# Scatter stage of a graph network on one core: eight tiles summed instead of nine, VectorE's work in shorter pieces, the last two tiles' products moved

## The chip, the cores and the metric

The kernel runs on one core of a Trainium2 chip. The metric is the device time of one execution in microseconds, the median of three runs. The profile is of one more execution, seen by the hardware profiler; its times are read in microseconds from the start of its span.

## What is computed

Four graph layers over 3125 nodes with 64 features and 103125 edges (the reference pads none, the kernel pads them to 103680). The change lies in the first layer, which gathers the messages of the edges at their source nodes. Cut to what matters:

```python
row, col = (edge_index[0], edge_index[1])          # src, dst; dst is sorted
cdiff = jnp.abs(curvature[row] - curvature[col])[:, None]
gate = jax.nn.sigmoid(cdiff * W_curv[:, 0] + b_curv)
msg = x[col] * gate
summed = jax.ops.segment_sum(msg, row, num_segments=N)
cnt = jax.ops.segment_sum(jnp.ones((msg.shape[0], 1), msg.dtype), row, num_segments=N)
mean = summed / jnp.maximum(cnt, 1.0)
```

The second layer needs `segment_sum(edge_attr, src)` of the 64 edge features too. Both sums and the count are made in one pass over the edges, the scatter stage.

## The kernel before

The scatter stage takes the edges in 30 chunks (`NCH`) of 27 tiles (`TC`) of 128 edges, an edge to a partition. For each edge a row of 129 numbers is made: 64 gated features, 64 edge features, a one. In each chunk the first 18 tiles (`SENT`) are **scattered**: TensorE adds up the rows of a tile that have the same source (fp32 product of `same` and `rows`, line 1118, called a pair since it is two passes), ScalarE copies the sums out of PSUM (line 845), and GpSimd issues an indirect DMA that adds them to one of four tables in HBM (line 1172), table number `at % NT` with `at` counting over two chunks. The last 9 tiles (`SUMMED`) are **summed** on chip: VectorE makes a one-hot of each tile against the first 3072 nodes (`node_hot`, line 893, called hot 0 to hot 8; two buffers, `HOTS`), and TensorE multiplies it with three bf16 parts of the rows (`node_products`, line 1100; 18 products of 512 columns for a tile) into six PSUM banks that stay for the whole stage. The last 53 nodes and the counts have their own small one-hots (`extra_hots`, lines 902 and 904) and products (`extras`, lines 1085 and 1090).

Each chunk also needs, ahead of its rows: the curvature of the source nodes (VectorE's `find` makes one-hots on lines 935 and 940, TensorE looks them up on line 1077, 81 narrow products, ScalarE holds them on line 853, VectorE picks on lines 967 and 968), the equality tiles (`compare`, line 948), the count of earlier equals (`count`, line 959), the filled-in features (`fill_lines`, line 987), the gate (`gate_arguments`, line 999, ScalarE's sigmoid, `gated`, line 1009), and the three bf16 parts (`leave_rest`, line 919, ScalarE's copies on lines 834 and 836, `low_part`, line 926).

All engines run their own instructions in the order in which they are written, and wait on semaphores. VectorE's order in `step(i)` is: hot 3 of chunk i-1, the rows' indices, fill, hot 4, gate arguments, hot 5, `find(i+1)`, hot 6, half of `compare(i+1)`, hot 7, the other half, hot 8, `gated(i)`, `extra_hots`, `leave_rest`, hot 0 of chunk i, `low_part`, half of `count(i+1)`, hot 1, the other half, hot 2, `add_extra`, `curvature(i+1)`. A hot waits until TensorE has used the one two before it. TensorE's order is: `look_up(i+1)`, `extras(i)` (which wait for `extra_hots` and `low_part`), six products, then 18 times a pair and three products, then the rest of the products of all nine tiles. SyncE loads the tile sources when `compare` is done, the edge rows when the pairs are done. On VectorE, TensorE and ScalarE two chunks are one turn of a hardware loop; the first and the last two steps stand outside.

```python
pe.wait_ge(split_made, c * 2 + 2)        # line 1087: low parts of this chunk
dve.wait_ge(sum_hot_used, c * SUMMED + (i + 1))   # line 892: hot i-2 used
```

## Time and profile before

| what | value |
|---|---|
| median of three runs | 6561.32 us (6558.0 to 6570.38) |
| profiled execution | 6561.49 us, span 6559.7 us |
| TensorE, VectorE, GpSimd, ScalarE busy over the span | 87%, 82%, 69%, 42% |
| scatter stage | from about 190 to 1541 us |
| mean granted TensorE clock | 0.921 |

The shares are averages over stages with different limits. Busy time of TensorE counts modelled ends that overlap, so for a price the distance between the starts of neighbours is used, not the duration. An idle time in brackets at the end of a row stands before the instruction, with what ended it; "issue" is time in which the engine waited for nothing that the profile shows.

### The profile page before, as it was taken

The page shows a single profiled execution, that of the slowest core. Times are in us where ns is not written, and L with a number is a line of the kernel's source. Part 1 is how long each engine was busy: PE and PEld are TensorE (multiplying, and loading weights), DVE is VectorE, ACT ScalarE, POOL GpSimd, SP SyncE. Part 2 cuts the span into 40 slices and gives each one's busy share as a digit, 9 for nine tenths or more (in the row PEclk, how much of TensorE's full clock was granted, in tenths as well). Part 3 has the DMA queues.
Part 4 walks back from the last instruction along what each step waited for, and adds up shares of the span by engine and source line. Part 5 has one row for each costly group of instructions (what it writes and reads, how often), then busy time and mean ns, then how long its engine had stood idle before and what let it go on. Part 6 is the DMA issues. An engine that isn't in the chain of part 4 may idle for free. (4 is left out here: it accounts for less than half of the span.)

```text
span 6559.7 us, 163897 instructions
## 1 busy us (share of the span) xinstructions
PE 5716.5 (87%) x63149; PEld 4163.2 (63%) x63149; DVE 5353.5 (82%) x10132; ACT 2749.4 (42%) x2184; POOL 4495.7 (69%) x3877
## 2 busy tenths in 40 slices
PE   1899999995799988999799997999889996699995
PEld 0455555552677766777577775777667775455554
DVE  4888888883599978999699996999789996766663
ACT  0333333331255554555355553555445553233331
POOL 3678887883377766777577775777667773477771
PEclk7999999997799988999799997999889997789886
DMA  8655555553133332333233332333323332122220
GB/s 291 111 95 100 97 101 100 93 85 73 47 117 115 119 109 81 116 125 117 77 115 117 115 120 74 115 117 123 103 80 126 117 115 73 41 80 75 77 80 24
DMA packets 393044, 664.69 MB, mean 101 GB/s; under 512 B 203832, under 2 KB 274275, under 8 KB 372120
## 3 DMA queue, kind: packets, MB, share of 16 engines
q0 software_dynamic: 185408, 160.08, 14.5%
q1 hardware_dynamic: 181092, 206.03, 11.5%
q10 hardware_dynamic: 26382, 296.81, 11.2%
q8 instruction: 55, 0.90, 0.1%
q14 instruction: 107, 0.88, 0.0%
HBM read 290.85 MB, written 371.77 MB: 101 GB/s over the span
## 5 line engine op out<-in xcount | busy, mean ns | idle before, releaser
L241 POOL DMA_INDIRECT sage_edges_got<-h_rows,all_index x2550 | 2603.4, 1021 | 1080.0 <-issue 1077.2
L299 PE MATMUL sage_edges_ps_feat<-sage_edges_hots,all_parts 125*64 125x320 bf16 x45000 | 3123.2, 300 | 186.9 <-DVE sage_edges_hots L263 178.4
L299 PEld LDWEIGHTS sage_edges_ps_feat<-sage_edges_hots,all_parts 125*64 125x64 bf16 x45000 | 2566.2, 110 | 725.8 <-DVE sage_edges_hots L263 263.3
L263 DVE TENSOR_SCALAR sage_edges_hots<-all_picked_src,all_node_id 125x1280 bf16<-125x1280 f16 x3750 | 1881.5, 566 | 118.0 <-PE sage_edges_ps_feat L299 58.6
L1172 POOL DMA_INDIRECT table<-scatter_sums,scatter_to_row x540 | 1101.2, 2039 | 307.0 <-ACT scatter_sums L845 170.4
L1100 PE MATMUL scatter_ps_node<-scatter_sum_hots,scatter_row_parts 128*128 128x512 bf16 x4860 | 1155.3, 381 | 38.3 <-DVE scatter_sum_hots L893 38.3
L1383 ACT ACTIVATE sage_edges_both<-sage_run_max 128x1728 f32<-128x1728 f32 x150 | 497.1, 3314 | 709.4 <-DVE sage_run_max L1415 705.0
L241 POOL DMA_INDIRECT last_edges_got<-h_rows,all_index x570 | 575.1, 1009 | 316.0 <-issue 297.5
L1100 PEld LDWEIGHTS scatter_ps_node<-scatter_sum_hots,scatter_row_parts 128*128 128x128 bf16 x4860 | 473.5, 98 | 496.2 <-DVE scatter_sum_hots L893 52.6
L1386 ACT ACTIVATE sage_edges_both<-sage_run_sum 128x1728 f32<-128x1728 f32 x150 | 495.9, 3306 | 504.7 <-DVE sage_run_sum L1415 504.7
L1415 DVE TENSOR_TENSOR_SCAN sage_run_max<-sage_edges_mask_max,sage_edges_ps_work 128x1792 f32<-128x1792 bf16 x150 | 583.0, 3887 | 5.2
L1415 DVE TENSOR_TENSOR_SCAN sage_run_sum<-sage_edges_mask_sum,sage_edges_ps_work 128x1792 f32<-128x1792 bf16 x150 | 583.0, 3887 | 5.1
L275 PE MATMUL last_edges_ps_feat<-last_edges_hots,all_parts 125*64 125x512 bf16 x4500 | 562.3, 414 | 27.1 <-DVE last_edges_hots L263 27.1
L263 DVE TENSOR_SCALAR last_edges_hots<-all_picked_src,all_node_id 125x1024 bf16<-125x1024 f16 x750 | 339.8, 491 | 172.6 <-PE last_edges_ps_feat L275 165.2
L275 PEld LDWEIGHTS last_edges_ps_feat<-last_edges_hots,all_parts 125*64 125x64 bf16 x4500 | 270.2, 120 | 298.6 <-issue 64.1
L893 DVE TENSOR_SCALAR scatter_sum_hots<-scatter_col_id,all_src_c 128x3072 bf16<-128x3072 f16 x270 | 278.8, 1033 | 170.7 <-PE scatter_ps_node L1100 131.0
L1377 ACT ACTIVATE sage_edges_ps_work<-sage_edges_got 128x1088 f32<-128x1088 f32 x150 | 314.8, 2099 | 145.9 <-DMA sage_edges_got<-h_rows,all_index 145.9
L1370 ACT ACTIVATE sage_edges_mask_max<-all_keep_big 128x1792 bf16 (+1 forms) x150 | 254.7, 1698 | 109.2 <-ACT sage_edges_both L1386 109.1
L845 ACT ACTIVATE scatter_sums<-scatter_ps_mixed 128x129 f32<-128x129 f32 x540 | 150.7, 279 | 330.8 <-PE scatter_ps_mixed L1118 330.8
L1118 PEld LDWEIGHTS scatter_ps_mixed<-scatter_rows,scatter_same 128*128 128x128 f32 x1080 | 204.3, 191 | 85.5 <-issue 11.6
L1372 ACT ACTIVATE sage_edges_mask_sum<-all_keep 128x1792 bf16 (+1 forms) x150 | 252.2, 1682 | 0.0
L1478 POOL DMA_INDIRECT sage_agg<-scan_rows,all_end_row x125 | 133.8, 1070 | 158.6 <-POOLq L1348 122.1
(353 smaller groups left out, 4593.5 us busy)
## 6 DMA issues: line engine op xcount, KB each, us to landing
scan_rows<-sage_edges_both ACTq DMA_DIRECT2D x150, 1728.0 KB
all_picked_src<-by_tile SPq DMA_DIRECT2D x180, 320.0 KB
sage_edges_got<-h_rows,all_index POOLq DMA_INDIRECT x2550
first_rows<-prep_zero SPq DMA_DIRECT2D x30, 877.5 KB
scatter_filled<-first_rows SPq DMA_DIRECT2D x30, 877.5 KB
scatter_rows<-in_edge SPq DMA_DIRECT2D x30, 864.0 KB, 6.1
sum_rows<-last_edges_both ACTq DMA_DIRECT2D x30, 864.0 KB
scatter_tile_hi<-hi_by_tile SPq DMA_DIRECT2D x30, 843.8 KB
```

What stands on the lines that cost most here:

```text
L241: pool.indirect_dma_start(got[:, k, i, :], None, rows, bass.IndirectOffsetOnAxis(ap=index[:, k, i:i + 1], axis=0)).then_inc(self.gathered[ ...
L263: nc.vector.tensor_scalar(hots[:, (k * NA + a) % RING, :], tile_src[0:NB, k, PICKED - self.xt:PICKED, :].rearrange("b t e -> b (t e)"), no ...
L275: ins = nc.tensor.matmul(ps_feat[side * D:(side + 1) * D, 0:SIDE_LAST * P], parts[:, a, s, :], hots[:, (k * NA + a) % RING, at:at + SIDE_L ...
L299: return nc.tensor.matmul(ps_feat[side * D:(side + 1) * D, q, 0:SPAN], parts[:, a, s, :], hots[:, (k * NA + a) % RING, at:at + SPAN], star ...
L893: v.tensor_scalar(sum_hots[:, (k * SUMMED + i) % HOTS, :], col_id[:, 0:FULL * 512], src_c[:, bass.ds(c * TC + (SENT + i), 1)], None, ALU.i ...
L1100: ins = nc.tensor.matmul(ps_node[:, p, :], row_parts[:, k, i, s, :], sum_hots[:, (k * SUMMED + i) % HOTS, p * 512:(p + 1) * 512], start=Fa ...
L1172: pool.indirect_dma_start(tables[at % NT], bass.IndirectOffsetOnAxis(ap=to_row[:, k, i:i + 1], axis=0), sums[:, k, i, :], None, compute_op ...
L1370: nc.scalar.activation(mm3, bc(keep_big[:, bass.ds(i, 1), :], [P, D, W1]), ACT.Copy).then_inc(masks, 1)
L1377: nc.scalar.activation(in3[:, :, 1:1 + source_rows.tp], got[:, k, :, :].rearrange("p t f -> p f t"), ACT.Copy).then_inc(source_rows.used[k ...
L1383: nc.scalar.activation(both[:, :, 0:D].rearrange("p t f -> p f t"), max3[:, :, 1:W1], ACT.Copy).then_inc(rows_ready, 1)
L1386: nc.scalar.activation(both[:, :, D:2 * D].rearrange("p t f -> p f t"), sum3[:, :, 1:W1], ACT.Copy).then_inc(rows_ready, 1)
L1415: v.tensor_tensor_scan(out[:], mask[:], turned, 0.0, keeps, joins).then_inc(scanned, 1)
```

## The change

`SUMMED` goes from 9 to 8, so `SENT` from 18 to 19. TensorE's products of tiles 6 and 7 of a chunk (`LATE = 2`) are issued in the next step, between `look_up` and `extras`. VectorE's `node_hot`, `extra_hots`, `leave_rest`, `low_part`, the second one-hot of `find` and both instructions of `curvature` are cut into pieces. GpSimd's waits for the tables are counted for each table, as 38 issues in two chunks aren't a multiple of four.

```diff
-SUMMED = 9
+SUMMED = 8
+LATE = 2
 SENT = TC - SUMMED
...
 PIECE = 9
+SHORT = 3
+PAIR = 2
...
                         dve.wait_ge(sum_hot_used, c * SUMMED + (i + 1))
-                        v.tensor_scalar(sum_hots[:, (k * SUMMED + i) % HOTS, :], col_id[:, 0:FULL * 512],
-                                        src_c[:, bass.ds(c * TC + (SENT + i), 1)], None,
-                                        ALU.is_equal).then_inc(sum_hot_made, 1)
+                        for n0, n in pieces(FULL * 512, FULL * 256):
+                            ins = v.tensor_scalar(sum_hots[:, (k * SUMMED + i) % HOTS, n0:n0 + n], col_id[:, n0:n0 + n],
+                                                  src_c[:, bass.ds(c * TC + (SENT + i), 1)], None, ALU.is_equal)
+                        ins.then_inc(sum_hot_made, 1)
...
-                        at = bass.ds(c * TC + SENT, SUMMED)
-                        v.tensor_tensor(rest_hot[:], bc(col_id[:, FULL * 512:N].unsqueeze(1), [P, SUMMED, REST]),
-                                        bc(src_c[:, at].unsqueeze(2), [P, SUMMED, REST]), ALU.is_equal).then_inc(extra_made, 1)
...
+                        for t0, n in pieces(SUMMED, 2 * SHORT):
+                            at = bass.ds(c * TC + (SENT + t0), n)
+                            ins = v.tensor_tensor(rest_hot[:, t0:t0 + n, :],
...
+                        for t0, n in pieces(SUMMED, SHORT):
+                            at = bass.ds(c * TC + (SENT + t0), n)
+                            ins = v.tensor_tensor(hot_hi[:, t0:t0 + n, :], bc(count_h[:].unsqueeze(1), [P, n, NB]),
...
-                        for t0, n in pieces(SUMMED, GR):
+                        for t0, n in pieces(SUMMED, PAIR):
...
-                        link(v.tensor_tensor(hot_lo[:, k, :, :], bc(count_h[:, 0:NA].unsqueeze(1), [P, TC, NA]),
...
+                        for t0, n in pieces(TC, PIECE):
+                            ins = v.tensor_tensor(hot_lo[:, k, t0:t0 + n, :], bc(count_h[:, 0:NA].unsqueeze(1), [P, n, NA]),
...
-                        link(v.tensor_tensor(picked[:], picked[:], hot_lo[:, k, :, :], ALU.mult))
-                        v.tensor_reduce(curv_src[:, k, :], picked[:], AX, ALU.add).then_inc(pick_used, 1)
+                        for t0, n in pieces(TC, PIECE):
+                            ins = v.tensor_tensor(picked[:, t0:t0 + n, :], picked[:, t0:t0 + n, :],
+                                                  hot_lo[:, k, t0:t0 + n, :], ALU.mult)
+                        link(ins)
+                        for t0, n in pieces(TC, PIECE):
+                            ins = v.tensor_reduce(curv_src[:, k, t0:t0 + n], picked[:, t0:t0 + n, :], AX, ALU.add)
+                        ins.then_inc(pick_used, 1)
...
                         def before_hot(j):
-                            if not first:
+                            if not first and j < SUMMED:
                                 node_hot(i - 1, 1 - k, j)
...
-                        node_products(c, k, 12 + SENT * 3, SUMMED * 3 * FULL)
+                        node_products(c, k, 12 + SENT * 3, (SUMMED - LATE) * 3 * FULL)
+
+                    def late_products(c, k):
+
+                        node_products(c, k, (SUMMED - LATE) * 3 * FULL, SUMMED * 3 * FULL)
...
                         if not last:
                             look_up(i + 1)
+                        if not first:
+                            late_products(i - 1, 1 - k)
                         extras(i, k)
...
                     step(NCH - 1, 1, NCH // 2 - 1, last=True)
+                    late_products(NCH - 1, 1)
...
+                    turns = [len(range(i, 2 * SENT, NT)) for i in range(NT)]
...
-                                pool.wait_ge(table_done[at % NT], g * (16 * 2 * SENT // NT) + 16 * (at // NT + 1))
+                                pool.wait_ge(table_done[at % NT], g * (16 * turns[at % NT]) + 16 * (at // NT + 1))
```

TensorE in the loop, from the last tile of a chunk to the leftover products of the next. `scatter_ps_node` is the sum over the first 3072 nodes, `scatter_turned_hot` the look-up's one-hot, `scatter_hot_hi` and `scatter_rest_hot` those of the counts and of the leftover nodes. Before:

```order
L1100 MATMUL scatter_ps_node<-scatter_sum_hots,scatter_row_parts 128x512 x18
L1128 REGISTER_ALU
L1073 REGISTER_ALU
L1077 MATMUL scatter_ps_mixed<-all_curv_part,scatter_turned_hot 128x25 x81
L1083 ISA
L1085 MATMUL scatter_ps_mixed<-scatter_hot_lo,scatter_hot_hi 125x25 x9
L1090 MATMUL scatter_ps_mixed<-scatter_rest_hot,scatter_row_parts 128x53 x27
```

The same place in the changed kernel (line 1118 is its `node_products`, 1095 its look-up, 1103 and 1108 its extras):

```order
L1118 MATMUL scatter_ps_node<-scatter_sum_hots,scatter_row_parts 128x512 x18
L1150 REGISTER_ALU
L1091 REGISTER_ALU
L1095 MATMUL scatter_ps_mixed<-all_curv_part,scatter_turned_hot 128x25 x81
L1117 REGISTER_ALU
L1118 MATMUL scatter_ps_node<-scatter_sum_hots,scatter_row_parts 128x512 x18
L1117 REGISTER_ALU
L1118 MATMUL scatter_ps_node<-scatter_sum_hots,scatter_row_parts 128x512 x18
L1101 ISA
L1103 MATMUL scatter_ps_mixed<-scatter_hot_lo,scatter_hot_hi 125x25 x8
L1108 MATMUL scatter_ps_mixed<-scatter_rest_hot,scatter_row_parts 128x53 x24
```

Thirty-six products now stand between the look-up and the extras; before, nothing did.

VectorE from hot 8 to the low parts, the stretch that TensorE's leftover products wait for. Before:

```order
L893 TENSOR_SCALAR scatter_sum_hots<-scatter_col_id,all_src_c 128x3072
L1009 TENSOR_TENSOR scatter_rows<-scatter_gate,scatter_fill_out 128x3x64 x9
L902 ISA
L902 TENSOR_TENSOR scatter_rest_hot<-scatter_col_id,all_src_c 128x477
L904 ISA
L904 TENSOR_TENSOR scatter_hot_hi<-all_count_h,all_src_hi 128x1125
L916 ISA
L919 TENSOR_TENSOR scatter_rows<-scatter_rows,scatter_row_parts 128x3x128 x3
```

The same place in the changed kernel, whose line 961 is the last compare:

```order
L961 TENSOR_SCALAR scatter_same<-scatter_tile_src,all_src_c 128x128
L1027 TENSOR_TENSOR scatter_rows<-scatter_gate,scatter_fill_out 128x3x64 x2
L1027 TENSOR_TENSOR scatter_rows<-scatter_gate,scatter_fill_out 128x2x64
L1027 TENSOR_TENSOR scatter_rows<-scatter_gate,scatter_fill_out 128x3x64 x6
L1027 TENSOR_TENSOR scatter_rows<-scatter_gate,scatter_fill_out 128x64
L907 ISA
L907 TENSOR_TENSOR scatter_rest_hot<-scatter_col_id,all_src_c 128x318
L907 ISA
L907 TENSOR_TENSOR scatter_rest_hot<-scatter_col_id,all_src_c 128x106
```

No hot stands ahead of the gated rows any more, and the one-hots behind them come in smaller instructions.

## Rows read from the trace of the kernel before

**Rows 1.** Windows, the stage: us, busy us (count) by engine, PEclk, DMA share, GB/s.
```profile
190.00:1530.00 1340.00, 1276.46 (x9227) 729.62 (x9228) 1151.30 (x3761) 450.66 (x815) 1092.00 (x535) 0.99 0.56 94
```

**Rows 2.** Single lines: duration ns min/median/max, first and last start; last row landing.
```profile
L1090 PE MATMUL scatter_ps_mixed<-scatter_rest_hot,scatter_row_parts x810: 185/186/228, 192.7 to 1502.4; 128*128 128x53 bf16 x162
...
L1172 POOL DMA_INDIRECT table<-scatter_sums,scatter_to_row x540: 1545/1759/8892, 198.1 to 1539.1; - x180
...
DMA to landing us min/median/max: 3.2/4.0/14.3
```

**Rows 3.** Timeline of VectorE, rest to gated rows: start, us, line, names, xcount, idle before.
```profile
701.10 1.02 DVE L893 TENSOR_SCALAR scatter_sum_hots<-scatter_col_id,all_src_c 128x3072 bf16<-128x3072 f16 x1 [2.31 <-PE scatter_ps_node L1100]
...
714.14 1.01 DVE L893 TENSOR_SCALAR scatter_sum_hots<-scatter_col_id,all_src_c 128x3072 bf16<-128x3072 f16 x1
715.07 1.37 DVE L935 TENSOR_SCALAR scatter_turned_hot<-scatter_tile_hi,all_lane 125x1152 bf16<-125x1152 f16 x3
716.36 0.85 DVE L940 TENSOR_TENSOR scatter_hot_lo<-all_count_h,all_src_lo 128x675 bf16<-128x675 bf16 x1
...
721.17 1.88 DVE L948 TENSOR_SCALAR scatter_same<-scatter_tile_src,all_src_c 128x128 f32<-128x128 f16 x9
...
723.30 1.02 DVE L893 TENSOR_SCALAR scatter_sum_hots<-scatter_col_id,all_src_c 128x3072 bf16<-128x3072 f16 x1 [0.25 <-PE scatter_ps_node L1100]
```

**Rows 4.** Timeline of VectorE, one-hots to the next chunk's hot 3.
```profile
728.02 0.68 DVE L902 TENSOR_TENSOR scatter_rest_hot<-scatter_col_id,all_src_c 128x477 bf16<-128x477 f16 x1
728.58 1.36 DVE L904 TENSOR_TENSOR scatter_hot_hi<-all_count_h,all_src_hi 128x1125 bf16<-128x1125 bf16 x1
729.82 1.52 DVE L919 TENSOR_TENSOR scatter_rows<-scatter_rows,scatter_row_parts 128x384 f32<-128x384 f32 x3
...
732.58 1.50 DVE L926 TENSOR_TENSOR scatter_row_parts<-scatter_rows,scatter_row_parts 128x384 bf16<-128x384 f32 x3 [0.30 <-ACT scatter_row_parts L836]
...
741.30 0.85 DVE L967 TENSOR_TENSOR scatter_picked<-scatter_picked,scatter_hot_lo 128x675 f32<-128x675 f32 x1
742.19 0.86 DVE L968 TENSOR_REDUCE scatter_curv_src<-scatter_picked 128x27 f32<-128x675 f32 x1
...
746.27 1.02 DVE L893 TENSOR_SCALAR scatter_sum_hots<-scatter_col_id,all_src_c 128x3072 bf16<-128x3072 f16 x1 [3.23 <-issue]
```

**Rows 5.** Timeline of TensorE over the same chunk.
```profile
689.87 0.88 PE L1090 MATMUL scatter_ps_mixed<-scatter_rest_hot,scatter_row_parts 128*128 128x53 bf16 x27 [0.73 <-DVE scatter_row_parts L926]
...
715.21 15.71 PE L1100 MATMUL scatter_ps_node<-scatter_sum_hots,scatter_row_parts 128*128 128x512 bf16 x72 [0.83 <-DVE scatter_sum_hots L893]
...
730.76 2.19 PE L1077 MATMUL scatter_ps_mixed<-all_curv_part,scatter_turned_hot 125*128 125x25 bf16 x81
...
734.13 0.87 PE L1090 MATMUL scatter_ps_mixed<-scatter_rest_hot,scatter_row_parts 128*128 128x53 bf16 x27 [0.65 <-DVE scatter_row_parts L926]
734.84 1.46 PE L1100 MATMUL scatter_ps_node<-scatter_sum_hots,scatter_row_parts 128*128 128x512 bf16 x6
```

**Rows 6.** Timeline of TensorE, the last chunk.
```profile
1501.70 0.88 PE L1090 MATMUL scatter_ps_mixed<-scatter_rest_hot,scatter_row_parts 128*128 128x53 bf16 x27 [2.87 <-DVE scatter_row_parts L926]
...
1518.70 22.82 PE L1100 MATMUL scatter_ps_node<-scatter_sum_hots,scatter_row_parts 128*128 128x512 bf16 x105
```

**Rows 7.** Timeline of GpSimd in the chunk of rows 3 to 5.
```profile
693.60 1.62 POOL L1172 DMA_INDIRECT table<-scatter_sums,scatter_to_row  x1 [0.78 <-ACT scatter_sums L845]
...
713.86 2.69 POOL L1172 DMA_INDIRECT table<-scatter_sums,scatter_to_row  x1 [0.30 <-issue]
...
724.86 8.85 POOL L1172 DMA_INDIRECT table<-scatter_sums,scatter_to_row  x1 [0.30 <-DMA table<-scatter_sums,scatter_to_row]
```

**Rows 8.** Windows and timeline of TensorE where the clock fell.
```profile
599.30:602.70 3.40, 3.40 (x25) 1.87 (x21) 3.40 (x26) 0.99 (x4) 0.00 (x0) 0.50 0.48 136
...
599.70 2.74 PE L1100 MATMUL scatter_ps_node<-scatter_sum_hots,scatter_row_parts 128*128 128x512 bf16 x6
```

More of the change, by code:

```diff
@@ L67 @@
 NGT = (NA + TG - 1) // TG
-assert CENTRE <= 2048 and 2 * NA % RING == 0 and EP >= E and TC % GR == 0 and SENT % 2 == 0 and 2 * SUMMED % HOTS == 0 and 2 * SENT % NT == 0
+assert CENTRE <= 2048 and 2 * NA % RING == 0 and EP >= E and TC % GR == 0 and 2 * SUMMED % HOTS == 0
 NEAR_GROUPS = ((0, 13), (13, NA))
@@ L924, in low_part @@
                         dve.wait_ge(split_held, c * 2 + 2)
-                        for t0, n in pieces(SUMMED, GR):
+                        for t0, n in pieces(SUMMED, PAIR):
                             ins = v.tensor_tensor(row_parts[:, k, t0:t0 + n, 2, :],
@@ L939, in find @@
                             dve.wait_ge(extra_used, c - 1)
-                        link(v.tensor_tensor(hot_lo[:, k, :, :], bc(count_h[:, 0:NA].unsqueeze(1), [P, TC, NA]),
-                                             bc(src_lo[:, bass.ds(c * TC, TC)].unsqueeze(2), [P, TC, NA]), ALU.is_equal))
+                        for t0, n in pieces(TC, PIECE):
+                            ins = v.tensor_tensor(hot_lo[:, k, t0:t0 + n, :], bc(count_h[:, 0:NA].unsqueeze(1), [P, n, NA]),
+                                                  bc(src_lo[:, bass.ds(c * TC + t0, n)].unsqueeze(2), [P, n, NA]),
+                                                  ALU.is_equal)
+                        link(ins)
                     def compare(c, k, i0, i1):
@@ L1177, in _ @@
                     for i in range(NT):
-                        pool.wait_ge(table_done[i], 16 * (1 + NCH * SENT // NT))
+                        pool.wait_ge(table_done[i], 16 * (1 + NCH // 2 * turns[i]))
         res = sb_top("res", [NB, NA, D])
```

8 lines of the change are left out of this document (6 added, 2 removed).

## The prediction, made before the changed kernel was run

> **What bounds the kernel now.** I read the stretches first: the scatter stage fills 190 to 1530 us of the 6559.7 us span, with TensorE busy 95%, VectorE 86% and GpSimd 81% of it at a granted clock of 0.99 [rows 1]. Three engines that full say little about which one sets the pace, so I read the start of the same instruction from chunk to chunk. The products of the leftover columns (line 1090, 27 a chunk) begin at 192.7 and the last of chunk 30 begins at 1502.4 [rows 2]: 29 chunks in about 1309 us, 45.1 us each. I call their first one **rest**.
>
> Then one chunk in order of time, VectorE beside TensorE, looking only at where either waits. TensorE waits twice a chunk, for VectorE both times: 0.83 us for hot 5 (the one-hot of the sixth summed tile) and 0.65 to 0.73 us for the low parts, just ahead of rest [rows 5]. VectorE waits for TensorE at hot 3, which needs tile 1 consumed: 2.31 us before 701.10 [rows 3]. These waits close a loop: rest(i) at 689.87, hot 3 at 701.10, the find (line 935) at 715.07, rest(i+1) at 734.13 [rows 3 to 5]. So C = 11.23 us (rest to hot 3), B = 13.97 us (hot 3 to find), A = 19.06 us (find to rest), sum 44.26. In every second chunk VectorE comes round its loop at hot 3: 3.23 us put down to "issue" and a start at 746.27, 12.14 us after rest [rows 4], so 45.3. TensorE's own work is full but has slack in the loop; the chain is VectorE's 33 us plus TensorE's 11. A tile of products less is therefore **not** worth its 18 products of 0.218 us (15.71 us / 72, [rows 5]), 3.9 us a chunk or 118 in all. It is worth what it takes out of A, B and C.
>
> **The change, part by part.** All prices are spacings, start to start.
>
> What pieces cost VectorE. A hot of 3072 elements occupies 0.93 us (714.14 to 715.07), the find's three of 1152 take 1.29 us, 0.43 each [rows 3]. The line through both is 0.263 ns an element plus 0.13 us fixed, so two halves of 1536 cost 0.13 more than one. For two-input compares, 477 elements take 0.56 us and 1125 take 1.24 [rows 4]: 1.05 ns an element plus 0.06 to 0.07 fixed.
>
> A, find to rest. Hot 8 is gone, from 723.05 (721.17 + 1.88) to 724.24 (723.30 + 0.94), its 0.25 us wait for tile 6 within: -1.19 [rows 3]. Hots 6 and 7 in halves +0.25. The low one-hot (675 elements) in three +0.14. A tenth compare in the second half: nine take 1.88 us, +0.21. The gated rows now in ten pieces, +0.05. Leftover and high one-hots, one tile less but more pieces, +0.03. Subtraction of the high part, 1.41 us for three of 384, becomes four of 256, -0.06. Hot 0 lies in the shadow of ScalarE's copy of the middle part, which ends the 0.30 us wait at 732.58 [rows 4]; the copy, a little over 1 us, has a ninth fewer elements and is about 0.1 shorter. Low parts -0.06. **A = 19.06 - 0.73 = 18.33.**
>
> B: three hots in halves, **+0.38**. Line 987 and 999 stay.
>
> C: 24 instead of 27 leftover products, -0.08; up to hot 3 TensorE does the same six products and pairs. In the looping chunks hot 3 comes from VectorE's own side (hot 2, curvature, 3.23 us of loop): hot 2 in halves +0.13 and the two curvature instructions, 0.89 us apart, in three pieces each +0.28 [rows 4], together +0.33.
>
> So a straight chunk goes from 44.26 to 43.83, a looping one from about 45.3 to 45.3: 14 x 0.43 + 13 x 0.02 = **-6.3 us**.
>
> The products of tiles 6 and 7 behind the look-up. Counting from rest(i): hot 5 is done at 11.15 + 14.35 = 25.5, tile 5 ends at 29.4, look-up 2.2 (2.19, [rows 5]) to 31.6, late tile 6 to 35.5, tile 7 to 39.4, the eight count products 0.6 to 40.0. Hots 6 and 7 are made by 29.1 and 32.0, in time. Hot 0, which now needs the late tile 6, is due at about 41: no wait. Behind the look-up nothing gets earlier: ScalarE takes the picked values only after the leftover products. TensorE's slack thus collects in one place: it waits from 40.0 to 43.8, **3.8 us instead of 0.7**, free in itself.
>
> The last two chunks. In the last step VectorE has no find or compare, and hots 7 and 8 waited for TensorE; rest is at 1501.70, with a TensorE wait of 2.87 us [rows 6], 44.3 after the one before. Now: tile 5 ends 29.4, hot 7 to 30.7, gated rows 3.8, extra one-hots 1.8, subtraction 1.35, copy 1.15, low parts 1.4: 40.3, so -4.0. After the last rest only products are left: 18 fewer, -3.9; one pair more, +0.2. (A pair is 0.18: 1502.4 to 1518.70 is 16.3 us for 60 products and 18 pairs, [rows 6].) Together -7.7; I keep **-7.3**, as the first chunk compares 19 tiles ahead of everything.
>
> The clock. At 599.30 to 602.70 the granted clock was 0.50, and six products took 2.74 us where 1.46 is usual [rows 5, 8]. TensorE had run only the look-up, the nine count products and a 0.7 us wait, 4.2 us without a wide product. Six of 29 chunks have that, each with 1.3 to 1.4 us on the path C. After the change the same stretch (count products, wait, leftover products) is 4.9 us and nearly all idle. No row shows how often the clock falls after that: between never (-8 us) and every chunk (+30 us). I take twice as often, since the length grows a little and the work in it shrinks: 6 x 1.35 = **+8 us**.
>
> GpSimd. 540 issues of 2039 ns [rows 2] and 0.30 us between: 42.1 us of 45.1; with 19 a chunk 44.5 us. That fits under 44.6 (the mean of my loop) plus 0.6 for the clock, but barely. An issue that starts under a long VectorE instruction ends late: 1.55 us alone, 2.69 across a hot and the find, 8.85 from the gated rows to the low parts [rows 7]. Halved hots shorten the small kind (about 0.2 us each for four a chunk). The long kind occurs in 28 of 29 chunks, in most ending at VectorE's 0.30 us wait, and goes through the three pieces of line 919 without end. I take it as it is.
>
> SyncE's loads stand where they stood, the two edge loads still released by the pairs and the compares, some 0.5 us later; they have 10 us in hand. Tables 0 and 1 are used again after two issues at the end of every second chunk, not four: an issue lands 4.0 us after its start in the median, 14.3 at most [rows 2], against 3.7 us to the second issue after it. Those last issues run under the edge loads, so I count 0.3 us in the median and some us now and then, which GpSimd's next chunk absorbs.
>
> Sum against the profiled execution (6561.5 us around a span of 6559.7; median of the runs 6561.3): 6561.5 - 6.3 - 7.3 + 8 = **6556 us**.
>
> The Trainium skill ("VectorE: DVE Perf Modes", The TRN2 errata) says that each instruction on SBUF data pays a fixed latency, 58 cycles of 0.96 GHz, and advises tiles of 512 elements or more; that speaks against this change. By its 0.06 us the 20 added pieces are an estimated 1.2 us a chunk, by my rows 1.9 (8 x 0.13 + 12 x 0.07); the trace agrees in kind, and for the wide one-input form shows double.
>
> **Rivals.**
> 1. The clock falls no oftener, or less. For it: a stretch of 4.9 us is hardly longer than 4.2. 6561.5 - 13.6 = 6548, down to 6540 if it never falls.
> 2. GpSimd becomes the bound; this ends **slower**. The long issue is released at VectorE's 0.30 us wait [rows 4, 7]. That wait shrinks: the copy is 0.1 shorter, hot 0 0.13 longer, 0.07 is left. If the issue misses it and stays through the low parts, it is 1.4 us longer: 44.5 + 1.4 + 0.3 (tables used again) = 46.2 a chunk against 45.1, 29 x 1.1 - 7.3 = +24: 6585 us. It decides from 45.4 us a chunk on. Against it: seven such cases exist already and show no longer chunk.
> The Trainium skill ("GPSIMD Engine Reference", Key points) has GpSimd contend with VectorE instructions with two SBUF inputs or in a 2-port mode; by that rule cutting them changes nothing in their sum, and the trace agrees with line 919's pieces.
> 3. The clock falls in nearly every chunk: 6578 us.
> 4. The change does what its size promises, TensorE being the bound: 118 - 29 x 0.2 us less, 6449. The waits of rows 3 to 5 speak against it.
>
> **How the numbers follow.** Forecast 0.42 (6550 to 6562, no measurable change), rival 1 0.31 (centre 6545), rival 2 0.12, rival 3 0.09, rival 4 0.02, something else 0.02 on either side. What a measurement can tell from no change is 0.2%, 13 us: below 6548 is faster, above 6574 slower. Faster 0.30: 0.24 of rival 1, rival 4, an edge of the forecast and the unknown. Slower 0.18: rival 2 and half of rival 3 with the unknown. Same is the rest, 0.52. The range leaves out rival 4, the far end of rival 2 and the best end of rival 1: 6538 to 6577; the forecast's own is 6548 to 6565.
>
> **What would show it.** Right: rest to rest 43.8 and 45.3 in turn; TensorE's wait before the leftover products 3 to 4 us; no wait for late hots; VectorE's wait at the low parts near 0.1. The clock step: count the chunks whose six products take 2.7 us. Rival 2: first issue of a chunk later than 3.7 us after rest, and chunks of 45.5 and more with GpSimd without a gap. The tail: last rest to the end of products near 36 us. Wrong: a loop that does not pass hot 3, or long issues that vanish and take something with them that I have not seen.

## The result, and the profile after

The changed kernel takes **6600.38 us** (median of 6 runs, 6590.16 to 6604.91) against 6566.16 for the kernel before in the same session: a ratio of 1.0049, 95% interval 1.0038 to 1.006. It is slower by about 34 us; forecast were 6556 us and a range up to 6577. The profiled execution is the slowest of the six, with a span of 6603.1 us. One of the twelve executions of the later run `before_fill` was in a slow state (9938.05 us at a mean granted clock of 0.638) and is left out of its median.

The stage window of the changed kernel, in the columns of [rows 1]:

```profile
190.00:1530.00 1340.00, 1175.64 (x8427) 682.04 (x8428) 1176.79 (x4368) 444.86 (x822) 1091.32 (x544) 0.94 0.58 95
```

The lines of its leftover products and of its scatters, in those of [rows 2]:

```profile
L1108 PE MATMUL scatter_ps_mixed<-scatter_rest_hot,scatter_row_parts x720: 184/223/230, 194.5 to 1544.5; 128*128 128x53 bf16 x180
...
L1198 POOL DMA_INDIRECT table<-scatter_sums,scatter_to_row x570: 1544/1580/9231, 200.0 to 1583.9; - x190
```

The granted clock of the stage fell from 0.99 to 0.94, VectorE is slightly busier, and the last leftover products start at 1544.5 where [rows 2] have 1502.4. These 42 us are about what the spans differ by (43.4), so the loss is in this stage. The median scatter issue fell from 1759 to 1580 ns, as halving was to bring. But the longest issue of a chunk grew, from 6.7 to 7.6 us in the mean, and took back most of what the short ones had given.

TensorE's timeline ahead of and behind rest, the place of [rows 5]:

```profile
739.54 2.19 PE L1095 MATMUL scatter_ps_mixed<-all_curv_part,scatter_turned_hot 125*128 125x25 bf16 x81
741.58 7.93 PE L1118 MATMUL scatter_ps_node<-scatter_sum_hots,scatter_row_parts 128*128 128x512 bf16 x36
749.87 0.63 PE L1103 MATMUL scatter_ps_mixed<-scatter_hot_lo,scatter_hot_hi 128*125 128x25 bf16 x8 [0.36 <-DVE scatter_hot_hi L913]
753.84 1.26 PE L1108 MATMUL scatter_ps_mixed<-scatter_rest_hot,scatter_row_parts 128*128 128x53 bf16 x24 [3.34 <-DVE scatter_row_parts L936]
754.92 2.74 PE L1118 MATMUL scatter_ps_node<-scatter_sum_hots,scatter_row_parts 128*128 128x512 bf16 x6
```

The window over the clock's fall, as in [rows 8]:

```profile
753.84:757.20 3.36, 3.36 (x30) 1.98 (x31) 3.36 (x23) 0.99 (x4) 2.75 (x3) 0.50 0.55 135
```

TensorE's slack does collect in one wait, 3.34 us in place of 0.65 to 0.73. Right behind it the granted clock is 0.50 and the six products take 2.74 us instead of 1.46. In the trace before this happens in 6 of the 27 chunks between the second and the 29th rest, in this one in **25**. In five of its chunks the clock also falls some 30 us behind rest, behind TensorE's wait for hot 5.

VectorE over the next chunk, the places of [rows 3, 4]:

```profile
761.92 1.15 DVE L897 TENSOR_SCALAR scatter_sum_hots<-scatter_col_id,all_src_c 128x1536 bf16<-128x1536 f16 x2 [2.90 <-PE scatter_ps_node L1118]
...
768.38 1.15 DVE L897 TENSOR_SCALAR scatter_sum_hots<-scatter_col_id,all_src_c 128x1536 bf16<-128x1536 f16 x2 [3.17 <-issue]
769.44 0.46 DVE L991 TENSOR_SCALAR scatter_dup<-scatter_dup 128x19 f32<-128x19 f32 x1
...
771.79 0.18 DVE L995 TENSOR_TENSOR scatter_to_row<-all_src_f,scatter_diff 128x19 int32<-128x19 f32 x1 [1.49 <-POOLq L1202]
...
783.40 1.38 DVE L897 TENSOR_SCALAR scatter_sum_hots<-scatter_col_id,all_src_c 128x1536 bf16<-128x1536 f16 x2
784.70 1.37 DVE L945 TENSOR_SCALAR scatter_turned_hot<-scatter_tile_hi,all_lane 125x1152 bf16<-125x1152 f16 x3
785.99 0.99 DVE L951 TENSOR_TENSOR scatter_hot_lo<-all_count_h,all_src_lo 128x225 bf16<-128x225 bf16 x3
```

Hot 2 starts 8.08 us after rest (753.84 to 761.92); without a fall it is 6.0. The hot at 783.40 occupies 1.30 us to the next start, not the 1.06 that my line gave for two halves. And there is a wait that my prediction nowhere has: 1.49 us at `to_row`. VectorE may overwrite a row of indices only when GpSimd has issued the fourth scatter of the chunk between (semaphore `sent`, line 1202), and GpSimd is late.

GpSimd's long issues in the same stretch:

```profile
743.24 1.55 POOL L1198 DMA_INDIRECT table<-scatter_sums,scatter_to_row  x1 [0.30 <-issue]
745.10 7.49 POOL L1198 DMA_INDIRECT table<-scatter_sums,scatter_to_row  x1 [0.30 <-issue]
...
794.42 8.15 POOL L1198 DMA_INDIRECT table<-scatter_sums,scatter_to_row  x1 [0.30 <-issue]
```

They end at 752.59 and 802.57, each 0.2 us behind the start of the low parts (752.37 and 802.35). The one in [rows 7] had ended at 733.71, 1.1 us behind it: that was a missed release as in rival 2. Such a miss occurs in 4 of the 27 chunks here, against 6 before, so it didn't become more frequent. Waits of the loop, 240 to 1501 us, as total us, times, longest; first TensorE's, then VectorE's, then GpSimd's:

```profile
PE scatter_ps_mixed L1108 <- DVE scatter_row_parts L936: 87.8, 27, 3.3
...
DVE scatter_to_row L995 <- POOLq L1202: 2.9, 2, 1.5
...
POOL table L1198 <- DMA table<-scatter_sums,scatter_to_row: 33.8, 40, 5.5
```

Per chunk (mean of the same 27, rest to rest), measured from the starts as in the prediction:

| kernel | chunk | C | B | A | falls of the clock at rest |
|---|---|---|---|---|---|
| before | 45.14 | 11.99 | 14.04 | 19.11 | 6 |
| forecast, falls in 12 | 45.1 | 12.5 | 14.35 | 18.33 | 12 |
| the change | 46.65 | 13.32 | 14.82 | 18.51 | 25 |

(The forecast's row has the prediction's A and B, and for C the mean over both kinds of chunk, 11.86, with 0.6 for the clock.) A chunk is 1.5 us longer than forecast: 0.8 of it in C, 0.5 in B, 0.2 in A.

### The profile page after: what moved, and what is told of

Read it like the earlier page. It is cut to its first block and busy times, and to the rows that moved or that the text cites. A ratio compares the mean times of both kernels' runs of the same rounds, so it can differ in the third digit from the quotient of the medians.

```text
span 6603.1 us, 163753 instructions
## 1 busy us (share of the span) xinstructions
PE 5655.9 (86%) x62549; PEld 4137.5 (63%) x62549; DVE 5395.3 (82%) x10792; ACT 2753.8 (42%) x2214; POOL 4529.9 (69%) x3907
## 5 line engine op out<-in xcount | busy, mean ns | idle before, releaser
L1198 POOL DMA_INDIRECT table<-scatter_sums,scatter_to_row x570 | 1138.9, 1998 | 314.0 <-ACT scatter_sums L848 151.7
L1118 PE MATMUL scatter_ps_node<-scatter_sum_hots,scatter_row_parts 128*128 128x512 bf16 x4320 | 1087.7, 392 | 58.5 <-DVE scatter_sum_hots L897 58.5
L1118 PEld LDWEIGHTS scatter_ps_node<-scatter_sum_hots,scatter_row_parts 128*128 128x128 bf16 x4320 | 426.5, 100 | 462.3 <-DVE scatter_sum_hots L897 76.0
L897 DVE TENSOR_SCALAR scatter_sum_hots<-scatter_col_id,all_src_c 128x1536 bf16<-128x1536 f16 x480 | 293.7, 653 | 173.7 <-PE scatter_ps_node L1118 126.1
L1136 PEld LDWEIGHTS scatter_ps_mixed<-scatter_rows,scatter_same 128*128 128x128 f32 x1140 | 224.3, 197 | 89.7 <-issue 7.7
```

The source lines that it names most:

```text
L897: ins = v.tensor_scalar(sum_hots[:, (k * SUMMED + i) % HOTS, n0:n0 + n], col_id[:, n0:n0 + n], src_c[:, bass.ds(c * TC + (SENT + i), 1)], ...
L1118: ins = nc.tensor.matmul(ps_node[:, p, :], row_parts[:, k, i, s, :], sum_hots[:, (k * SUMMED + i) % HOTS, p * 512:(p + 1) * 512], start=Fa ...
L1198: pool.indirect_dma_start(tables[at % NT], bass.IndirectOffsetOnAxis(ap=to_row[:, k, i:i + 1], axis=0), sums[:, k, i, :], None, compute_op ...
```

## The experiments

Every experiment ran beside the kernel before; ratios are against it. Its median lay between 6563.0 and 6567.2 us in these sessions, so a difference of two medians from different sessions is good to some 4 us at best; the 95% intervals of the ratios reach 6 to 12 us to either side. A trace shows one execution alone, and what follows the stage differs by up to 28 us between the profiled executions. So a price is also given by the **end of the stage**, the end of its last summing product in the trace: 1541.5 us before, 1581.4 in the change. Two causes lay open: the clock behind TensorE's longer wait, and GpSimd, loaded by a nineteenth scatter. The first three runs make a square of the two with the change; the next ones undo its other parts. "Falls at rest" are those behind the wait ahead of the leftover products. A table at the end of this section has all runs.

**fill.** Twelve products of zeros, 512 columns each, in TensorE's wait; they add nothing to the sums.

```diff
+                        for p in range(12):
+                            nc.tensor.matmul(ps_node[:, p % FULL, :], zero_h[:], bc(zero_h[:, 0:1], [P, 512]), start=False,
+                                             stop=False, skip_group_check=True)
                         pe.wait_ge(split_made, c * 2 + 2)
```

> The changed kernel with twelve more products of zeros, 512 columns each (12 x 0.218 = 2.6 us), added by TensorE to the same sums behind the count products, in the 3.3 us in which it waits for the low parts. If the half-speed stretches after that wait are what made the change slower (clock theory), they go, rest to hot 2 is 6.0 us again instead of 7 to 8.5, and the time falls from 6600 to 6545 to 6565. If GpSimd's nineteenth issue is the cause (GpSimd theory), the time stays above 6585, with the first issue of a chunk 6 to 14 us after rest. If it is the price of the pieces on VectorE, it stays too, at 6590 or more.

Measured: 6581.74 us, 1.0024 [1.0011, 1.0038], between the two expectations. No fall at rest is left, C is 11.88, the chunk 45.65. The clock is shown as a cause, worth 19 us here by the medians and 31 by the ends of the stage, but 15 us of loss against the kernel before remain. Not every fall is gone: in ten of the 27 chunks the clock now falls behind the wait for hot 5. TensorE's timeline and the window behind one such wait:

```profile
312.35 4.87 PE L1121 MATMUL scatter_ps_node<-scatter_sum_hots,scatter_row_parts 128*128 128x512 bf16 x14 [2.99 <-DVE scatter_sum_hots L897]
...
312.36:315.76 3.40, 3.40 (x9) 1.19 (x10) 3.16 (x8) 3.40 (x3) 3.10 (x2) 0.50 0.47 39
```

A is 18.95 us in these chunks and 18.43 in the others. The waits of VectorE for GpSimd grew, from 2.9 to 14.7 us in the profiled runs:

```profile
DVE scatter_to_row L995 <- POOLq L1205: 14.7, 7, 3.3
```

**light** and **light_fill.** GpSimd issues fifteen of the nineteen scatters, without and with the zero products (the output lacks the last four tiles' sums).

```diff
-                            for i in range(SENT):
+                            for i in range(SENT - 4):
                                 pool.wait_ge(sums_held, c * SENT + (i + 1))
```

> The changed kernel with GpSimd issuing only 15 of the 19 scatters of a chunk (the last four tiles are left out of the tables, so the output lacks them). GpSimd theory: the time falls below 6565, and VectorE no longer waits before its row indices. Clock theory: the clock still falls in 25 of 27 chunks and the time stays at 6580 to 6600; only the late starts of GpSimd's chunks go.

> Both edits: 15 issues a chunk and the twelve products of zeros. Clock theory: about the same as with the products of zeros alone, within 8 us. If the two causes add, it is lower than either by what the other took off. By the sum of the prediction without its clock term (rest to rest 43.8 and 45.3 in turn) it is 6548.

Measured: 6583.93 us, 1.0024 [1.0015, 1.0034], with 27 falls at rest, and 6547.11 us, 0.9968 [0.9954, 0.9982], with none there and seven behind hot 5's wait; neither has a wait at `to_row`. So with GpSimd out of the way the falls at rest cost 37 us, and with nineteen scatters 19. GpSimd's load costs 16 us beside the falls and 35 us without them. By these medians each would hide part of the other. The ends of the stage (change 1581.4, `fill` 1550.2, `light` 1566.6, `light_fill` 1534.2) say that they simply add: 31 and 32 us for the falls, 15 and 16 for GpSimd. So both are shown as causes; whether they overlap is not. That 6547 is the 6548 of the prediction's sum without its clock term is luck: the chunk is 45.06 us, where the sum had 44.6.

**s8_pieces** (late products undone, `LATE = 0`).

> The changed kernel with the products of tiles 6 and 7 put back ahead of the look-up: eight tiles summed, pieces, nothing late. TensorE then has 2.2 us of look-up, 0.6 of count products and the wait in one stretch, some 7 us without a wide product instead of 5. Clock theory: the clock falls in every chunk and stays down longer, time 6600 to 6625, slower than the change. If the late products themselves were what costs, it is faster than 6590.

Measured: 6599.03 us, 1.0049 [1.0032, 1.0066], 27 falls at rest, just below what clock theory expected. By the medians the late products are worth nothing in this company; the stage ends at 1590.0, 9 us later than in the change.

**pieces** (nine tiles summed, no late products, only the shorter pieces).

> The kernel before with VectorE's instructions in the change's pieces alone (nine tiles summed, nothing late). The prediction's prices (0.13 us for a hot in halves, 0.07 for the others) give three hots +0.38 between hot 3 and the find and +0.3 to 0.7 between the find and rest, so 45.9 to 46.2 a chunk and 6580 to 6595. The runs without falls and with fifteen issues showed 14.70 instead of 14.04 us from hot 3 to the find; by that it is 6590 to 6600. If shorter pieces let GpSimd's issues through (longest issue of a chunk under 4 us instead of 6.7), GpSimd's busy time falls from 37.0 to under 33 us a chunk, without which the pieces bought nothing.

Measured: 6637.34 us, **1.011** [1.0094, 1.0125], a chunk of 47.79 with A 19.97 and 23 falls; TensorE's wait ahead of rest is 1.55 us. So with a mean wait of 1.55 us, behind the look-up and nine count products, the clock fell in 23 chunks of 27, and the pieces are no small price: 73 us with the falls, above every expectation. They bring GpSimd's busy time down from 37.0 to 36.0 us a chunk, where under 33 was hoped for.

**s8_late** (pieces undone) and **s8_late_fill** (the same with the zero products).

> The change without its pieces: eight tiles summed, two late. Clock theory with VectorE's price of the pieces: the falls stay (over 20 of 27 chunks), rest to rest is 0.6 to 1.0 us shorter than the change's 46.65, time 6572 to 6585. If the pieces help GpSimd, this is slower than the change, above 6605, with longest issues of 9 us.

> Eight tiles summed, two late, no pieces, and the twelve products of zeros in TensorE's wait. Without falls and without the price of the pieces the loop is 43.4 to 43.9 us in straight chunks and 44.9 to 45.2 in looping ones; if GpSimd keeps up (44.5 us of issues a chunk) the time is 6535 to 6550 and beats both kernels. If GpSimd is the bound then, rest to rest is 45 to 46 in all chunks and the time 6560 to 6580.

Measured: 6580.36 us, 1.0018 [1.0007, 1.0029], and 6588.1 us, 1.0027 [1.0017, 1.0037]; the chunks are 46.61 and 46.19. The falls at rest go from 12 to none, those behind hot 5's wait stay (14 and 15), and the medians show no gain (the profiled execution of `s8_late`, 6599.31 us, is the slowest of its twelve). B is 16.4 us in both, where it is 14.15 with fifteen scatters (`whole_light_fill` below): here GpSimd sets the pace. VectorE's waits in the second:

```profile
DVE scatter_to_row L995 <- POOLq L1205: 69.1, 26, 3.9
```

In 26 chunks, 69.1 us. With whole instructions GpSimd is busy 39.6 us a chunk, with pieces 38.0. So the pieces relieve GpSimd, as they were meant to, but they don't pay: with them the change takes 6600.38 us, without them 6580.36 (1.0049 and 1.0018 of the kernel before).

**late** (nine tiles, whole instructions, only the late products) and **before_fill** (the kernel before with three zero products in its wait of 0.7 us).

> The kernel before with the products of the last two tiles behind the look-up alone. Look-up, count products and wait no longer follow one another, so TensorE has no stretch of 4.2 us without wide products: clock theory expects no falls (6 before) and 6553 to 6560, 8 us below the kernel before. If the late products hold up hots 0 and 1 and with them VectorE, it is slower than before, 6575 or more.

> The kernel before with three zero products in TensorE's wait of 0.70 us ahead of the leftover products. If its six falls of the clock belong to this wait, they go, at 1.35 us each: 8 us less, 6558. If they move to the wait for hot 5 instead, as in the run with only the late products, no gain or up to 9 us more: 6566 to 6575.

Measured: 6568.78 us, 1.0004 [0.9995, 1.0013], and 6560.76 us, 0.9996 [0.9984, 1.0009]. In neither does the clock fall at rest, and neither gains, since it falls elsewhere. Against `late`, measured beside it, `s8_late` has one summed tile less and one scatter more, and takes 12 us longer: even the part of the change that was to save work costs time. TensorE's and VectorE's timelines in `late`:

```profile
490.82 9.63 PE L1118 MATMUL scatter_ps_node<-scatter_sum_hots,scatter_row_parts 128*128 128x512 bf16 x36 [2.07 <-DVE scatter_sum_hots L897]
...
496.72 1.02 DVE L897 TENSOR_SCALAR scatter_sum_hots<-scatter_col_id,all_src_c 128x3072 bf16<-128x3072 f16 x1 [0.82 <-PE scatter_ps_node L1118]
...
500.60 1.34 DVE L897 TENSOR_SCALAR scatter_sum_hots<-scatter_col_id,all_src_c 128x3072 bf16<-128x3072 f16 x1 [1.00 <-PE scatter_ps_node L1118]
```

and the window behind that wait:

```profile
490.82:494.20 3.38, 3.38 (x9) 1.23 (x10) 3.14 (x7) 3.38 (x3) 3.08 (x2) 0.57 0.38 35
```

Behind the wait of 2.07 us for hot 5 the clock is at 0.57 for the window; the products slow down, VectorE waits twice for hot buffers, and A is 21.06 instead of 19.13. That happens in nine looping chunks of `late` and in eight of `before_fill`. A fall costs 1.93 us here, more than the 1.35 at rest. (The profiled execution of `late`, 6586.61 us, is the slowest of its twelve, so nine falls may be more than it usually has.)

**late_fill5.** As `late`, with six zero products ahead of hot 5's.

```diff
                             if s == p == 0:
+                                for z in range(6 if i in (5,) else 0):
+                                    nc.tensor.matmul(ps_node[:, z % FULL, :], zero_h[:], bc(zero_h[:, 0:1], [P, 512]),
+                                                     start=False, stop=False, skip_group_check=True)
                                 pe.wait_ge(sum_hot_made, c * SUMMED + (i + 1))
```

> The kernel before with only the late products (nine tiles summed, no pieces), and six zero products in TensorE's wait of 2.07 us for hot 5. In the run without them the clock fell to half in nine of the looping chunks right behind that wait, VectorE then waited twice for hot buffers (0.82 and 1.00 us) and the chunk took 1.93 us more: 17 us in all. If the fall belongs to that wait, it goes: 6551 us, and the late products alone are worth 15 us. If the fall only moves to another wait, 6569.

Measured: 6558.36 us, 0.9996 [0.9986, 1.0006]; 6551 was expected if the falls went. No fall in the 27 chunks, looping chunks 45.54 instead of 46.88, but the straight ones 44.81 instead of 44.33: there the zeros are in the way.

**late_fill_loop.** The same in the looping chunks alone (`i == 5 and k == 0`).

> Nine tiles summed, no pieces, late products, and six zero products ahead of hot 5 in the looping chunks alone (in both kinds they took all falls of the clock away but cost the straight chunks 0.5 us, where TensorE hardly waits there). The straight chunks return from 44.81 to 44.33: 14 times 0.5 = 7 us less than 6558, so 6551, under the kernel before by 12 to 15 us. If the clock now falls in the straight chunks at that wait, each costs up to 1.9: 6558 or more.

Measured: **6550.49 us, 0.9983** [0.9974, 0.9992], straight chunks 44.33, looping 45.44, no fall. Of the kernels whose work is whole this is the fastest: 13 us under the kernel before (5 to 17 by the interval) and 50 under the change. The profiled execution is the fastest of its eleven, 6537.64 us at a mean clock of 0.926. The slowest took 6565.15 at 0.922, so falls may be left in others. In the profiled one the stage ends at 1535.1, 6 us earlier than in the kernel before.

**index_later.** As `fill`, with the row indices moved behind the scan and hot 4.

```diff
-                        index_rows(i, k, q, link)
                         fill_lines(i, link)
                         before_hot(4)
+                        index_rows(i, k, q, link)
```

> The changed kernel with the twelve zero products in TensorE's wait, and VectorE's three row-index instructions moved from ahead of the scan of the filled lines to behind it and behind hot 4, about 5.8 us later. In the run with the zero products alone VectorE waited 14.7 us in all at this place for GpSimd's fourth issue. If that wait is lost time, it is gone and the chunk falls from 45.65 to about 45.1 us, the kernel to about 6567 us. If GpSimd is the bound and only shows at this door, the wait reappears elsewhere (for the sums, or at the row indices again), the chunk stays at 45.6 and the kernel at 6582.

Measured: 6583.85 us, 1.0036 [1.0023, 1.0048]. The wait did not go:

```profile
DVE scatter_to_row L995 <- POOLq L1205: 18.9, 9, 6.4
```

GpSimd starts its chunks 15.5 us after rest, where it was 10.0 in `fill`. The place of the wait is not the cause; GpSimd's lag grows until it meets it. (The clock falls behind hot 5's wait in thirteen chunks here.)

**hots_whole.** As `index_later`, with the one-hots of 3072 whole and only the rest in pieces.

> As the run before it, with the eight one-hots of a chunk in one instruction of 3072 again and everything else in pieces. If the half one-hots are the greater part of the price of the pieces (1.10 to 1.30 us each instead of 0.93 in the trace), 8 times 0.2 to 0.37 = 1.6 to 2.9 us of VectorE a chunk come back, less what isn't on its path: chunk 44.3 to 44.8, kernel 6545 to 6558. If the halves are what keeps GpSimd's issues short, its busy time a chunk goes from 38.0 toward 39.6 us, its lag returns as a wait and the kernel stays at 6567 or rises to 6588.

Measured: 6615.9 us, 1.0089 [1.0072, 1.0107], above both guesses. VectorE waits 57.0 us at `to_row`, and GpSimd is busy 39.7 us a chunk, against 38.9 in `index_later` with halves. So it is the halved hots that relieve GpSimd. The median is 28 us above that of `s8_late_fill`, where everything is whole. The traces show a part of this: the ends of the stage are 12 us apart (1575.6 and 1564.0), and the clock, with 14 and 15 falls behind hot 5's wait, is at its lower level for 85 us here and 51 there. What makes these falls longer stays open: the two kernels differ in the small pieces and in the place of the row indices, and no run takes these apart.

**one_less_fill.** As `fill`, with eighteen scatters (the output lacks the last tile's sums; `SENT - 1` in place of `SENT - 4`).

> The change with twelve zero products and eighteen of its nineteen scatters (the output lacks the last one). If the nineteenth scatter made GpSimd the bound, VectorE's waits at the row indices (14.7 us) and the rest of the difference between 45.65 us with nineteen and 45.06 with fifteen go at once: 45.1 a chunk, about 6549 to 6555 us. If the difference grows evenly with each scatter (contention), one of four is a quarter of it: 45.5, 6575.

Measured: 6551.48 us, 0.9983 [0.9974, 0.9992], chunk 45.11. Thirty of the 35 us go with **one** scatter of nineteen; by the ends of the stage (1550.2, 1535.3 and 1534.2 with nineteen, eighteen and fifteen) 15 of 16. VectorE's wait, and GpSimd's two for its work and its tables:

```profile
DVE scatter_to_row L995 <- POOLq L1206: 0.8, 1, 0.8
...
POOL table L1202 <- ACT scatter_sums L848: 116.0, 84, 7.1
POOL table L1202 <- DMA table<-scatter_sums,scatter_to_row: 25.7, 36, 4.1
```

So it is GpSimd at its limit, and no contention that grows with each issue: from eighteen to fifteen only 4 us follow (the chunk goes from 45.11 to 45.06), although the long issues go with them (the longest of a chunk is 7.7 us in the mean with eighteen and 2.3 with fifteen).

**whole_light_fill.** Fifteen scatters, zero products, late products, no pieces (the output again lacks four tiles).

> Eight tiles summed, late products, twelve zero products in TensorE's wait, no pieces, and fifteen of the nineteen scatters (the output lacks the last four). Against the same kernel with pieces (45.06 us a chunk, 6547 us) it gives the pieces' price on VectorE alone. If whole instructions cost what they do in the kernel before, the stretches are 11.2 to 12.2, 14.0 and 18.1, the chunk 43.3 to 44.1, the kernel 6495 to 6525 us: pieces 1.0 to 1.7 us a chunk. If the stretches are set by TensorE or ScalarE and not by VectorE, it stays at 45.0 and 6547.

Measured: 6498.42 us, 0.9901 [0.9886, 0.9916], chunk 43.26 (C 11.62, B 14.15, A 17.50). The pieces cost VectorE 6547.11 - 6498.42 = **49 us**, or 1.80 us a chunk. Some 5 us of this are the seven falls that `light_fill` has behind hot 5's wait and this kernel hasn't. How the rest comes about is seen by laying VectorE beside GpSimd in the same chunk, from hot 5 to the second half of the compares. With pieces (`light_fill`):

```profile
716.79 1.14 DVE L897 TENSOR_SCALAR scatter_sum_hots<-scatter_col_id,all_src_c 128x1536 bf16<-128x1536 f16 x2
717.85 1.68 DVE L945 TENSOR_SCALAR scatter_turned_hot<-scatter_tile_hi,all_lane 125x1152 bf16<-125x1152 f16 x3
...
723.70 1.36 DVE L897 TENSOR_SCALAR scatter_sum_hots<-scatter_col_id,all_src_c 128x1536 bf16<-128x1536 f16 x2
724.98 0.86 DVE L961 TENSOR_SCALAR scatter_same<-scatter_tile_src,all_src_c 128x128 f32<-128x128 f16 x4
...
717.30 1.55 POOL L1202 DMA_INDIRECT table<-scatter_sums,scatter_to_row  x1 [0.30 <-issue]
...
723.12 1.55 POOL L1202 DMA_INDIRECT table<-scatter_sums,scatter_to_row  x1 [0.30 <-issue]
```

Whole (`whole_light_fill`):

```profile
696.24 1.01 DVE L897 TENSOR_SCALAR scatter_sum_hots<-scatter_col_id,all_src_c 128x3072 bf16<-128x3072 f16 x1
697.17 1.37 DVE L945 TENSOR_SCALAR scatter_turned_hot<-scatter_tile_hi,all_lane 125x1152 bf16<-125x1152 f16 x3
...
702.30 1.05 DVE L897 TENSOR_SCALAR scatter_sum_hots<-scatter_col_id,all_src_c 128x3072 bf16<-128x3072 f16 x1
703.26 1.03 DVE L961 TENSOR_SCALAR scatter_same<-scatter_tile_src,all_src_c 128x128 f32<-128x128 f16 x4
...
695.96 2.69 POOL L1202 DMA_INDIRECT table<-scatter_sums,scatter_to_row  x1 [0.30 <-issue]
```

From hot 5 to the compare behind hot 7 it is 8.19 us (716.79 to 724.98) with pieces and 7.02 whole (696.24 to 703.26). Whole, the issue is stretched to 2.69 us by the hot and the find and VectorE loses next to nothing. In pieces the issue takes 1.55 us, and VectorE pays: the find itself, which the change does not touch, takes 1.60 us (717.85 to 719.45) instead of 1.29, and the hot at 723.70, beside the issue at 723.12, 1.28 instead of 0.96. Over the 27 chunks a hot during which an issue starts or ends occupies 1.14 us in halves (1.35 at most) and 0.98 whole (1.24 at most); one with no issue beside it 1.06, as forecast, and 0.93. The find takes 1.36 in the mean with pieces and 1.29 whole.

The profiled executions side by side. "Rest" and "hot 5" are the chunks of 27 in which the clock falls at rest and behind the wait for hot 5; the end of the stage and the chunk are in us.

| run | profiled execution | end of the stage | chunk | rest | hot 5 |
|---|---|---|---|---|---|
| before | 6561.49 | 1541.5 | 45.14 | 6 | 0 |
| the change | 6604.91 | 1581.4 | 46.65 | 25 | 5 |
| fill | 6571.73 | 1550.2 | 45.65 | 0 | 10 |
| light | 6576.89 | 1566.6 | 46.24 | 27 | 1 |
| light_fill | 6550.88 | 1534.2 | 45.06 | 0 | 7 |
| s8_pieces | 6597.51 | 1590.0 | 47.00 | 27 | 8 |
| pieces | 6637.34 | 1620.0 | 47.79 | 23 | 0 |
| s8_late | 6599.31 | 1575.4 | 46.61 | 12 | 14 |
| s8_late_fill | 6593.67 | 1564.0 | 46.19 | 0 | 15 |
| late | 6586.61 | 1555.8 | 45.55 | 0 | 9 |
| before_fill | 6567.77 | 1553.7 | 45.47 | 0 | 8 |
| late_fill5 | 6553.95 | 1546.0 | 45.16 | 0 | 0 |
| late_fill_loop | 6537.64 | 1535.1 | 44.86 | 0 | 0 |
| index_later | 6581.44 | 1563.1 | 46.08 | 0 | 13 |
| hots_whole | 6601.40 | 1575.6 | 46.55 | 0 | 14 |
| one_less_fill | 6554.65 | 1535.3 | 45.11 | 0 | 7 |
| whole_light_fill | 6498.33 | 1483.2 | 43.26 | 0 | 0 |

## Why the prediction was wrong, point by point

From a kernel of whole instructions and a GpSimd far from its limit, at 6498 us, the runs lead to the result in three steps: pieces on VectorE +49, the clock at rest +37, four more scatters +16 gives 6600. Each step is the difference of two neighbours, so that they add up tests nothing, and in another order the sizes differ: taken off the change by itself, the pieces give 20 us (`s8_late`), the clock 19 (`fill`), four scatters 16 (`light`) and the late products nothing (`s8_pieces`).

- **Pieces on VectorE: mis-sized where GpSimd's issues stand beside them.** The term "0.13 more than one" holds for halves alone (1.06 us). Where an issue starts or ends during them it is 0.2 in the mean and up to 0.4 in `light_fill`, and the find, left as it was, gets longer too. On the path it is 1.80 us a chunk, 0.2 of it the seven falls. My sum has about 1.3: 1.0 written out, and five smaller pieces at 0.07, netted there against the ninth tile. The low one-hot went the other way: 1.11 us in three against 1.09 whole, where I added 0.14.
- **A, B, C: right where nothing disturbs them.** Two straight chunks of `fill` (from 331.37 and 1062.97) have C 11.14, B 14.35 and A 18.31 and 18.33, 43.81 and 43.82 us in all, where 11.15, 14.35, 18.33 and 43.83 were forecast. With whole instructions A is 17.50, and my A without its own pieces (0.79) is 17.54. But most chunks are disturbed: B is 14.70 in the mean even with GpSimd light, and 14.82 in the change.
- **The ends: right but for a fall.** The last rest to the last product is 36.09 us in every run of the changed order without a fall there, forecast near 36; in the changed kernel itself 37.7. The step to the last rest is 41.0 in `fill`, forecast 40.3, and 42.6 in the change.
- **The stretch of TensorE's wait: right in kind.** 3.25 us in the mean for 3.8; VectorE's wait at the low parts is gone.
- **The clock: the step that failed first.** "Twice as often" was a choice between never and every chunk, and 25 of 27 was the truth. Rival 3 had the mechanism and the condition. Its size I took as 1.35 us a fall, which `light` against `light_fill` bears out: 37 us for 27. What no part of the prediction had is that the clock falls behind the wait for hot 5 too, in 5 chunks of the change and in up to 15 of other runs.
- **GpSimd: the step that failed second.** "That fits under 44.6, but barely" and "which GpSimd's next chunk absorbs": it does not. (19 issues at 2.34 us are 44.4 us, where the sum had 44.5.) In the trace GpSimd has 38.3 us of issues and 5.7 between them, 44.0 a chunk, and with that little slack a delay stays. Its first issue came 8.2 us after rest in the mean instead of 4.2, and its waits for tables rose from 12.1 to 33.8 us, 15.4 of it in four waits for table 0, which at the end of every second chunk comes round after two issues. In the change itself, where the falls make the chunk 46.65 us, VectorE waits only 2.9 us for GpSimd; with the falls at rest gone it is 14.7. Rival 2's place was wrong, as long issues missed their gap no more often than before, but its condition, GpSimd's chunk reaching that of VectorE, was met. One scatter fewer takes it away.
- **The range.** It took each rival by itself. The clock and GpSimd are no alternatives, and both occurred; together they cost 53 us by the medians (6600 - 6547) and 47 by the ends of the stage.

The Trainium skill ("GPSIMD Engine Reference", Key points) says that GpSimd contends with VectorE instructions of a 2-port mode or with two SBUF inputs. I had read from it that cutting them changes nothing in their sum. The runs show otherwise: an issue of 2.69 us becomes 1.55, and VectorE's instructions grow instead. The contention stays and in part changes sides: `light_fill` has 2.0 us less of GpSimd's issues a chunk than `whole_light_fill`, and a chunk 1.80 us longer, of which 1.3 is my price of the pieces by themselves.

The Trainium skill ("TensorE: Matmul & The Clock Gate", "A second HAM failure mode: psum-queue depth-cycling") tells of a matmul loop that idles briefly and often between its groups of products, so that the clock swings between its two levels. The runs agree in kind: behind the wait at rest, 0.7 us in the kernel before and 3.3 in the change, the granted clock falls to 0.50 in 6 and 25 chunks of 27.

## What to carry to other kernels

When slack is gathered into one wait of TensorE, price the clock there as if it fell every time, and then look for the next wait of the loop, for the fall moves to it; a few products of zeros in the right wait, and only where TensorE does wait, are the cure that held (13 us here, with an interval from 5 to 17). An engine whose work is within 2% of the loop (44.5 us of 45.1 in the forecast) must be counted as a bound, not as one that fits. Cutting VectorE's instructions to let GpSimd in moves the cost from the one to the other: it can pay only where GpSimd is the bound, and even there it did not here (6600 us with the pieces, 6580 without). GpSimd was brought to its limit by the same change, to save TensorE 118 us of products that it had slack for.

## What the runs showed of the hardware

- Behind look-up, count products and a wait of 0.7 us the clock fell in 6 chunks of 27, with a wait of 1.55 us in 23 (`pieces`). In `late`, where 36 wide products stand behind the look-up, the wait was 0.84 us and it fell there in none. When one wait is filled or moved, it falls behind another in the same loop: in nine and eight chunks of `late` and `before_fill` (2.07 us of idle in the one shown), in ten of `fill` (2.99 us).
- A GpSimd issue that starts or ends during a whole hot of VectorE makes it 0.05 us longer in the mean (0.98 against 0.93, 1.24 at most), during two halves 0.08 (1.14 against 1.06, 1.35 at most). The uncut find grows from 1.29 to as much as 1.60 beside pieces and not at all without them.
- The last scatter of nineteen costs 30 us in the kernel with pieces by the medians and 15 by the ends of the stage, three more before it 4 and 1 us together.
